# Experts' choice: ranks and shares on token partitions, the slot table from one-hots of 32 and 8, the key as float bits, shares stored beside rows

**Profile.** The page is one execution under the profiler, slowest core; times in us unless marked ns, Lnnn a source line. Parts: engine busy times, 40 slices in busy tenths (PEclk is TensorE's granted clock), DMA queues, the critical chain, the costliest instruction groups (busy, mean ns, idle before and its releaser), DMA issues. The chain is left out here.

```text
span 2047.7 us, 31477 instructions
## 1 busy us (share of the span) xinstructions
PE 1712.8 (84%) x10315; PEld 1180.7 (58%) x10316; DVE 1176.8 (57%) x2170; ACT 891.0 (44%) x1648; POOL 564.4 (28%) x395
## 2 busy tenths in 40 slices
PE   5989999999778998789999765999988999823794
PEld 3347777777567997489999642333333333512583
DVE  5557787878553445411111164988877788758313
ACT  2477777776223333534444222266654656410111
POOL 0009999999501110033333203000000000000241
PEclk9889999999989999889999987799998999865697
DMA  2005565556341000557777506202010020020354
GB/s 76 3 11 114 118 120 116 122 113 124 72 161 52 0 0 13 184 157 212 236 217 210 162 9 221 57 2 56 2 46 13 2 57 2 1 83 0 119 164 128
DMA packets 90868, 182.01 MB, mean 89 GB/s; under 512 B 12706, under 2 KB 51964, under 8 KB 85228
## 3 DMA queue, kind: packets, MB, share of 16 engines
q1 hardware_dynamic: 64956, 136.70, 21.0%
q0 software_dynamic: 25792, 43.79, 12.0%
HBM read 120.06 MB, written 31.03 MB: 74 GB/s over the span
## 5 line engine op out<-in xcount | busy, mean ns | idle before, releaser
L1962 DVE TENSOR_REDUCE heads_partial<-heads_round 128x1 f32<-128x401 f32 (+11 forms) x715 | 370.0, 575 | 91.6 <-PE heads_round L1864 40.2
L590 POOL TENSOR_TENSOR mamba_read<-mamba_state,mamba_c_all 128x1024 f32<-128x1024 f32 x128 | 323.9, 2740 | 156.9 <-DVE mamba_state L570 155.1
L1946 ACT ACTIVATE heads_probs<-heads_scores 128x1024 f32<-128x1024 f32 (+4 forms) x296 | 260.3, 918 | 217.6 <-PE heads_scores L1896 108.7
L570 DVE TENSOR_TENSOR_SCAN mamba_state<-mamba_decay,mamba_a_log,mamba_ring 128x512 f32<-128x512 f32 x192 | 230.9, 1261 | 57.9 <-ACT mamba_decay L533 32.9
L1864 PE MATMUL heads_round<-heads_k,heads_q 96*128 96x401 bf16 (+11 forms) x715 | 229.3, 363 | 27.9 <-DVEq L1977 16.3
L533 ACT ACTIVATE mamba_decay<-mamba_dt,mamba_rate 128x512 f32<-128x512 f32 x256 | 184.3, 720 | 104.7 <-DVE mamba_state L570 100.4
L477 PEld LDWEIGHTS mamba_ring<-mamba_diag_b,mamba_x 128*128 128x128 f32 x1536 | 180.0, 192 | 26.3 <-issue 21.7
L1864 PEld LDWEIGHTS heads_round<-heads_k,heads_q 96*128 96x128 bf16 x715 | 63.6, 99 | 216.2 <-DVE heads_partial L1962 154.2
L477 PE MATMUL mamba_ring<-mamba_diag_b,mamba_x 128*128 128x128 f32 x1536 | 181.2, 275 | 2.2 <-issue 2.2
L1893 PE MATMUL heads_scores<-heads_q,heads_k 99*128 99x512 bf16 (+4 forms) x592 | 171.6, 360 | 5.0 <-issue 5.0
L489 PE MATMUL mamba_y_ps<-mamba_read,ident 128*128 128x512 f32 x288 | 137.9, 601 | 32.2 <-POOL mamba_read L590 32.2
(11 more groups left out here) (448 smaller groups left out, 2758.1 us busy)
## 6 DMA issues: line engine op xcount, KB each, us to landing
route_W<-in_L_ffn_W_dram SPq DMA_DIRECT2D x39, 1024.0 KB
mamba_inner<-mamba_read POOLq DMA_DIRECT2D x56, 512.0 KB, 5.4
mamba_c_all<-mamba_spread SPq DMA_DIRECT2D x64, 256.0 KB, 3.2
heads_q<-heads_q SPq DMA_DIRECT2D x20, 384.0 KB, 5.9
heads_k<-heads_k SPq DMA_DIRECT2D x20, 300.2 KB, 9.0
route_b<-in_L_ffn_b_dram SPq DMA_DIRECT2D x39, 128.0 KB, 3.2
choice_W<-in_L_ffn_W1T_dram SPq DMA_DIRECT2D x8, 512.0 KB, 3.7
choice_W<-in_L_ffn_W3T_dram SPq DMA_DIRECT2D x8, 512.0 KB, 4.6
```

The source lines that it names most:

```text
L570: nc.vector.tensor_tensor_scan(state[p % STATES][:, u % PAIR, :], decay[u % DECAYS][:], ring[:, slot_of_unit[u] % RING, :], carry[:, n, m: ...
L590: nc.gpsimd.tensor_tensor(read[p % READS][:], state[p % STATES][:], c_all[k % 2][:].unsqueeze(1).broadcast_to([P, PAIR, C]), ALU.mult).the ...
L1946: nc.scalar.activation(probs[u % 2][0:m, 2 * p:2 * p + 2, c:512], scores[p][0:m, :, c:512], ACT.Exp, scale=SCALE).then_inc(probs_ready, 1)
L1962: V.reduce_max(partial[:, j * GT + t, c:c + 1], source[:, 0:size], AX_X).then_inc(piece_done, 1)
```

**Timings so far.**

| what | value |
|---|---|
| time, median of 3 (lowest to highest) | 2046.61 us (2044.84 to 2046.8) |
| the profiled execution's own time | 2049.41 us |
| its span in the profile | 2047.7 us |
| mean granted TensorE clock | 0.909 |
| busy, of the span: PE, DVE, ACT, POOL | 84%, 57%, 44%, 28% |
| 1822.00 to 1878.50 us (56.5 us): DVE busy, PE busy, PEclk | 50.23 us, 5.70 us, 0.50 |
| 1888.00 to 1912.00 us (24 us): DVE busy, PE busy, PEclk | 22.59 us, 21.71 us, 0.50 |
| 1926.00 to 2028.00 us (102 us): DVE busy, PE busy, PEclk | 16.78 us, 86.39 us, 0.99 |

**Computes.**

```python
def _L1_ffn_ref(x, Wg, W1, W2, W3):
    B, T, C, H, E = (4, 512, 256, 512, 8)
    n = b * t                                  # 2048
    capacity = max(1, int(CAPACITY_FACTOR * n / e))   # 256
    x_flat = x.reshape(n, c)
    scores = (x_flat @ Wg.T).T
    top_vals, token_idx = jax.lax.top_k(scores, capacity)
    token_w = jax.nn.softmax(top_vals, axis=-1)
    xg = x_flat[token_idx]
    h = jax.nn.silu(jnp.einsum('eic,ehc->eih', xg, W1)) * jnp.einsum('eic,ehc->eih', xg, W3)
    y = jnp.einsum('eih,ech->eic', h, W2) * token_w[..., None]
    out = jnp.zeros_like(x_flat).at[token_idx.reshape(-1)].add(y.reshape(-1, c))
    return out.reshape(b, t, c)
...
x = _layernorm(x + _L1_ffn_ref(x, L1_ffn_Wg, L1_ffn_W1, L1_ffn_W2, L1_ffn_W3), axis=-1)
```

**Change tried.** The scores are kept, reduced and transposed in pieces of 512 and 128 columns while the search runs. The search key is kept as the float's bits, so a pass sets it by an exclusive or. The level is turned by one transpose, and ranks, shares and marks are made with tokens on partitions, [128, 16 x 8]; counts before a token come from matmuls with a triangle and with ones. A slot is split into its low 5 and high 3 bits: the table comes from 32 matmuls of one-hots of 32 (for four experts at once) with one-hots of 8 that carry tile and place. The softmax sum comes from a matmul; the shares are stored as 8 more columns of the rows in DRAM (2048 pieces of 32 bytes) and fetched with the rows. The weights of the first two experts are loaded, and the rows of the first two fetched, in the first block; four row buffers take the place of two, and TensorE's loop over experts is written out.

```diff
-    INFO = 5
-    rows_in = nc.dram_tensor("choice_rows_in", [S, D], F32).ap()
+    LO, HI, QUAD = 32, CAP // 32, 4
+    rows_in = nc.dram_tensor("choice_rows_in", [S, D + E], F32).ap()
...
+        W1 = [keep(f"W1_{h}", [P, DB, HF]) for h in range(2)]
+        W3 = [keep(f"W3_{h}", [P, DB, HF]) for h in range(2)]
+        W2 = [keep(f"W2_{h}", [P, HB, D]) for h in range(2)]
+        rows = [keep(f"rows{h}", [P, CB, D + E]) for h in range(4)]
+        W_loaded = [outer.enter_context(nc.semaphore(f"choice_W_loaded{h}")) for h in range(2)]
+        fetched = [outer.enter_context(nc.semaphore(f"choice_fetched{h}")) for h in range(2)]
+        rows_out_stored = outer.enter_context(nc.semaphore("choice_rows_out_stored"))
+        def load(sp, e, h):
+            for to, what in ((W1[h], w["W1T"]), (W3[h], w["W3T"]), (W2[h], w["W2T"])):
+                sp.dma_start(to[:], what[:, bass.ds(e, 1), :, :].rearrange("p a b c -> p (a b) c")).then_inc(W_loaded[h], 16)
+        def fetch(e):
+            for c in range(CB):
+                nc.gpsimd.indirect_dma_start(rows[e % 4][:, c, :], None, rows_in,
+                                             bass.IndirectOffsetOnAxis(ap=token[:, e * CB + c:e * CB + c + 1], axis=0)).then_inc(fetched[e % 2], 16)
...
+            def place(e, q):
+                return (slot_info[q * LO:(q + 1) * LO].rearrange("p (g a) c v -> p a g c v", a=QUAD)[:, e],
+                        slot_ps[e * LO:(e + 1) * LO, :, e, :, q, :])
...
                 @block.sync
                 def _(sp):
                     sp.dma_start(wg[:], w["WgT"]).then_inc(loaded, 16)
-                    sp.dma_start(rows_in.rearrange("(t p) d -> p t d", p=P), X[:]).then_inc(rows_stored, 16)
-                    sp.dma_start(rows_out.rearrange("(t p) d -> p t d", p=P), X[:]).then_inc(rows_stored, 16)
+                    sp.dma_start(rows_in.rearrange("(t p) d -> p t d", p=P)[:, :, 0:D], X[:]).then_inc(rows_stored, 16)
+                    sp.dma_start(rows_out.rearrange("(t p) d -> p t d", p=P), X[:]).then_inc(rows_out_stored, 16)
+                    load(sp, 0, 0)
+                    load(sp, 1, 1)
+                    sp.wait_ge(shares_ready, 1)
+                    sp.dma_start(rows_in.rearrange("(t p) d -> p t d", p=P)[:, :, D:D + E], share_of[:]).then_inc(shares_stored, 16)
                 @block.gpsimd
                 def _(pool):
...
+                    pool.wait_ge(top_kept, 1)
+                    pool.wait_ge(turned_kept, 4)
+                    nc.gpsimd.tensor_tensor(less_top[:], scoreT[:], top_of[:].unsqueeze(1).broadcast_to(TE), ALU.subtract).then_inc(less_ready, 1)
+                    pool.wait_ge(chance_ready, 1)
+                    pool.wait_ge(taken_ready, 1)
+                    nc.gpsimd.tensor_tensor(masked[:], chance[:], taken[:], ALU.mult).then_inc(masked_ready, 1)
+                    pool.wait_ge(inverse_ready, 1)
+                    pool.wait_ge(masked_ready, 1)
+                    nc.gpsimd.tensor_tensor(share_of[:], masked[:], inverse[:].unsqueeze(1).broadcast_to(TE), ALU.mult).then_inc(shares_ready, 1)
+                    pool.wait_ge(rows_stored, 16)
+                    pool.wait_ge(shares_stored, 16)
+                    pool.wait_ge(token_ready, 1)
+                    fetch(0)
+                    fetch(1)
                 @block.tensor
                 def _(pe):
...
                         for b in range(DB):
                             last = nc.tensor.matmul(score_ps[:, c, :], wg_rep[:, b, :, :].rearrange("p e j -> p (e j)"),
                                                     xT[:, b, c * 512:(c + 1) * 512], start=(b == 0), stop=(b == DB - 1))
-                    last.then_inc(scores_ready, 1)
+                        last.then_inc(scores_ready, 1)
...
                     for n in range(PASSES):
                         pe.wait_ge(enough_ready, n + 1)
                         nc.tensor.matmul(nib_ps[:, 0:1], same[:].rearrange("p e j -> p (e j)"), enough[:],
                                          start=True, stop=True).then_inc(nibble_ready, 1)
...
+                        if n < 4:
+                            pe.wait_ge(scores_kept, 4)
+                            if n >= 2:
+                                pe.wait_ge(turned_kept, n - 1)
                             for t in range(4):
-                                last = nc.tensor.transpose(turned[m % 2][:, t, :], what[:, (q * 4 + t) * P:(q * 4 + t + 1) * P], ident[:])
+                                last = nc.tensor.transpose(turned[n % 2][:, t, :], scores[:, (n * 4 + t) * P:(n * 4 + t + 1) * P], ident[:])
                             last.then_inc(turned_ready, 1)
+                        if n == 4:
+                            pe.wait_ge(top_all_ready, 1)
+                            nc.tensor.transpose(top_ps, top_all[:], ident[:]).then_inc(top_turned, 1)
+                    pe.wait_ge(found_ready, 1)
+                    nc.tensor.transpose(found_ps, found_all[:].bitcast(F32), ident[:]).then_inc(found_turned, 1)
+                    pe.wait_ge(marks_ready, 2)
...
                     for t in range(TILES):
...
+                        nc.tensor.matmul(count_ps, ones[:], marks[:, t, 0, :], start=(t == 0), stop=(t == TILES - 1))
+                    nc.tensor.matmul(prefix_ps, before[:], marks[:], start=True, stop=False)
+                    for t in range(TILES - 1):
+                        last = nc.tensor.matmul(prefix_ps[:, t + 1:], ones[:], marks[:, t:t + 1].broadcast_to([P, TILES - 1 - t, 2, E]),
+                                                start=False, stop=(t == TILES - 2))
+                    last.then_inc(counted, 1)
+                    pe.wait_ge(masked_ready, 1)
+                    pe.wait_ge(turned_kept, 4)
+                    nc.tensor.matmul(sum_ps, ones_f[:], masked[:], start=True, stop=True).then_inc(summed, 1)
+                    pe.wait_ge(tiles_ready, 1)
+                    pe.wait_ge(places_ready, 1)
+                    for t in range(TILES):
+                        if t % PT == 0:
+                            pe.wait_ge(low_ready, t // PT + 1)
+                        for g in range(E // QUAD):
+                            es = slice(g * QUAD, (g + 1) * QUAD)
+                            last = nc.tensor.matmul(slot_ps[:, g].rearrange("p a c q v -> p (a c q v)"),
+                                                    hot_low[:, t, es, :].rearrange("p e l -> p (e l)"),
+                                                    info[:, t, es, :, :].rearrange("p e h v -> p (e h v)"),
+                                                    start=(t == 0 and g == 0), stop=(t == TILES - 1 and g == E // QUAD - 1),
+                                                    skip_group_check=True)
+                    last.then_inc(table_ready, 1)
                 @block.scalar
                 def _(act):
...
+                    for c in range(4):
+                        act.wait_ge(scores_ready, c + 1)
+                        nc.scalar.activation(scores[:, c * 512:(c + 1) * 512], score_ps[:, c, :], ACT.Identity).then_inc(scores_kept, 1)
+                    act.wait_ge(top_ready, 1)
...
+                    nc.scalar.activation(top_all[:], ones_f[:], ACT.Identity, bias=top[:], scale=0.0).then_inc(top_all_ready, 1)
+                    for q in range(4):
+                        act.wait_ge(turned_ready, q + 1)
+                        nc.scalar.activation(scoreT[:, q * 4:q * 4 + 4, :],
+                                             turned[q % 2][:].rearrange("p t (e j) -> p t e j", j=COPIES)[:, :, :, 0], ACT.Identity).then_inc(turned_kept, 1)
+                    act.wait_ge(top_turned, 1)
+                    nc.scalar.activation(top_of[:], top_ps.rearrange("p (e j) -> p e j", j=COPIES)[:, :, 0], ACT.Identity).then_inc(top_kept, 1)
+                    act.wait_ge(less_ready, 1)
+                    nc.scalar.activation(chance[:], less_top[:], ACT.Exp).then_inc(chance_ready, 1)
+                    act.wait_ge(high_ready, 1)
+                    nc.scalar.activation(info[:, :, :, :, 1], hot_high[:], ACT.Identity, scale=place_no[:]).then_inc(places_ready, 1)
+                    act.wait_ge(table_ready, 1)
+                    for e in range(2, 4):
+                        for q in range(QUAD):
+                            to, what = place(e, q)
+                            nc.scalar.activation(to, what, ACT.Identity).then_inc(copied_by_act, 1)
                 @block.vector
                 def _(dve):
...
+                    for n in range(PASSES):
+                        shift = 32 - BITS * (n + 1)
+                        link(V.tensor_scalar(steps[:, n:n + 1], step_i[:], shift, None, ALU.logical_shift_left))
+                        link(V.tensor_scalar(worth[:, n:n + 1], step_pos[:], float(2 ** shift) if n else 1.0, None, ALU.mult))
...
-                    def decode():
+                    link(V.tensor_tensor(cand[:], steps[:, 0:1], unused[:], ALU.bitwise_or))
```

(142 more changed lines are left out.)

99 lines of the change are left out of this document (30 added, 69 removed).

**Estimate beforehand.** It took a serial chain, almost all on VectorE, as the bound: first fetch 50 us earlier plus 0.5 us for rows landing sooner, experts' loop and tail unchanged; 2046.6 minus 50.5 gives 1996 us, range 1988 to 2005.

**Effect.** The edit saved 2.7% of the run time.

The changed kernel takes 1991.09 us, median of 4 executions (1984.27 to 1998.64), against 2046.70 us for the kernel before (median of 4 too, 2044.84 to 2049.77): a ratio of 0.9728, 95% interval 0.9691 to 0.9765. The profiled execution took 1990.75 us, its span is 1989.0 us, the mean granted TensorE clock 0.923.

The account below looks back on a forecast made before the run.

Parts of the forecast that it names:

- one serial chain: Score matmuls to first expert: almost all on VectorE, TensorE mostly waiting; what is saved comes off the end one for one.
- five comparisons and a product of 1,024 elements: Slot table's one-hots: six VectorE operations of about 1.2 us, from 1848.5 to near 1856.3 us, replacing a 25.16 us loop.
- the first pass: Search start: scores in four pieces with the maximum folded in let passes start near 1812.1 us, 4 us earlier.
- a pass: Search: each pass loses five links of 0.16 us, about 0.19 with gaps, taking 3.3 us in place of 4.24.
- the barrier would end about as late: Between the blocks: four fetches issued before the block ends and rows land sooner, but the barrier ends about as late.
- rows that land sooner: After the first fetch: fetches issued ahead and weights already in bring rows sooner, counted as 0.5 us.
- this store, not the table, releases the first fetch: Before the first fetch: shares ready near 1853, store allowed 9 us, fetch near 1862.5; slot table ready earlier, at 1859.6.
- turning the level, marking, counting and ranking: Search end (1839.2) to one-hots (1848.5): level and marking 1.7 us, counting about 4, eleven operations of 0.19 to 0.35.
- the 32 counting matmuls: Ranking, between marking and one-hots: the 32 small counting matmuls take about 4 us.
- the end of the table: After the one-hots, near 1856.3 us: last matmuls, sixteen small copies and casts give the slot table at 1859.6.
- the other terms: Rest of the sum to first fetch: earlier search start, 3.3 us passes, six one-hot operations of about 1.2 us.

**Why the prediction was right, and where a step of it missed.**

The forecast was 1996 us in a range of 1988 to 2005; the kernel took 1991.09 us, 55.6 us less than before. The main cause: between the scores and the first expert the stage is one serial chain, almost all on VectorE (busy for 84.84 of the 96.68 us from the first search pass to the first fetch before, for 37.94 of 45.85 us after), and the change made that chain 55.0 us shorter. The first fetch of rows, counted here from the stage's first load, is issued at 61.02 us, in place of 115.99, and nothing behind it changed by more than half a microsecond. Putting the old slot table back alone cost 16.3 us, putting the old search back alone 10.3 us, both together 26.6 us; the kernel with both put back still beat the one before by 27.9 us in this stage. Up to the first fetch the three losses are 15.8, 10.9 and 26.0 us: parts that add up within 0.7 us lie one behind the other on one chain.

- Ranks and shares with tokens on partitions are the largest part, 27.0 us (34.22 to 7.22). This is read from the two traces and agrees with the 27.9 us that remained; the old ranks were not put back alone. Eight experts fill 128 partitions only by being repeated 16 times, so each operation ran over 2048 elements a partition (2.29 us, a scan 4.42 us). With tokens on the partitions there are 128 elements (0.23 to 0.51 us), and matmuls take over the counting. Not all of it is the layout: about 11 of the 34.2 us were the shares (6.0 us to make them, 3.4 to turn them, 1.8 to split them into three parts). Their products now run on GpSimd, the shares reach the experts with the rows, and VectorE keeps a sum and a reciprocal of 0.5 us. No run separates the layout from this move.
- The slot table gave 15.9 us; its stretch shrank by 17.2, of which 1.3 us are the first fetch, issued 0.88 us behind the tokens in place of 2.20 as it no longer waits for a second block. 128 comparisons of 256 elements in 25.16 us became five comparisons and a product of 1,024 elements in 7.7 us (forecast 7.8). An element costs more than before, about 1.2 ns against 0.8; the gain is that a slot number split into 32 and 8 needs 6,144 elements a partition and not 32,768.
- The search gave 10.7 us: the first pass came 4.1 us earlier (4 us forecast), and a pass took 3.34 us in place of 4.23 (3.3 us forecast).
- The loads of weights and fetches of rows ahead of the barrier between the two blocks gave little. With both behind the barrier the stage lost 2.4 us, of which 1.1 us are a later rise of TensorE's clock. In the changed kernel the rows are in, but the first transposes wait for the barrier, which GpSimd reaches only after issuing four fetches: with two of them behind the barrier the transposes came 2.6 us sooner. The forecast, that the barrier would end about as late, held, but its sum added 0.5 us of gain for rows that land sooner: from first fetch to first transposes 7.39 us became 7.80, a loss of 0.4.
- **The step that missed**: "this store, not the table, releases the first fetch". The store of the shares, 2,048 pieces of 32 bytes, was given 9 us after the 8.8 us of a store of 2,048 pieces of 1,024 bytes, which had moved 2 MB beside another 2 MB. It landed in 4.4 us, 0.5 us before the table was ready. With zeros stored early in its place, and no late store at all, the first fetch came at 61.05 us against 61.02, so the late store costs nothing. This step made the forecast 2.0 us too long. The 9 us are the price beside other traffic: the early zeros, issued right behind the loads of the weights, took 9.8 us.
- Two terms of the sum were too large as well: turning the level, marking, counting and ranking took 7.2 us where 9.3 us were summed, mainly as the 32 counting matmuls took 2.4 us and not 4; the end of the table took 2.7 us and not 3.3. With the store that is 4.7 us, and the other terms were together 0.1 us too small: forecast 65.7 us from first load to first fetch, measured 61.0.

The measured medians differ by 55.6 us and the stage by 54.6 us; the other 1.0 us is less than the spread of the stages ahead, which hold unchanged code and in the eight traces ended within 6.0 us of each other. Why the changed kernel's executions spread over 14 us, those before over 5, was not tried and stays open.

With the change TensorE idled 10.7 us ahead of the first transposes; the gate matmuls behind them ran first at 0.50 of 2.4 GHz and then at 1.00. By the Trainium skill, "TensorE: Matmul & The Clock Gate", section "What's actually happening", the array is throttled by default and activity releases it; the trace agrees.

**What to carry to other kernels.**

Read a serial stage as a chain of start times: what shortens a link is worth its full length, and undoing one part at a time shows whether the parts add up. Where few rows are repeated to fill the partitions, look for the layout that puts the long axis on them; the gain is in the number of elements per partition. A one-hot of 256 can be built from one of 32 and one of 8, again for fewer elements. Price a DMA of many small pieces by a row of small pieces beside like traffic, not by the same count of large ones, and before calling it the releaser compare its landing with the other waits that end there.

**What the runs showed of the hardware that was not expected.**

- A store of 2,048 pieces of 32 bytes, with the DMA queues otherwise idle, landed 4.3 to 4.6 us after its issue in four traces with the new slot table, and in 3.0 and 2.9 us in the two with the old table; what makes the difference was not tried. Right behind the loads of the weights it took 9.8 us.
- The 16 first gate matmuls took between 5.23 and 6.68 us in eight traces with the same instructions: the rise of the granted clock from 0.50 to 1.00 fell between the fourth and the seventh microsecond after their start. It moves a result by 1.5 us, more than some changes are worth.
- A GpSimd product of 128x128 (the shares) took 1.33 us beside VectorE's one-hots of 1,024 elements from two SBUF tensors. With the old table, whose loop has one tensor input, the same product took 0.45 us. By the Trainium skill, "GPSIMD Engine Reference", section "8. Key points", GpSimd shares its SBUF interfaces with VectorE and contends with its instructions of two SBUF inputs; the trace agrees. VectorE seems to pay too: of its four equal one-hots the one that began beside the end of this product took 1.48 us, the others 1.17 to 1.21, and its rank, which began beside GpSimd's product of the masked shares, took 0.51 us where other operations of 128x128 took 0.23 to 0.29. The product of the shares was off the path, those two operations are on it: about 0.5 us, an estimate from these durations, as no run takes the products away.
